# Loads, first normalisation and first projection in one program, by groups of four token tiles

**Trace summary.** One profiled execution on the slowest core, in us unless ns is written; L12 is line 12 of the kernel. 1 busy time (PEld: TensorE's weight loads), 2 busy tenths in 40 slices (PEclk: granted clock), 3 DMA queues, 4 the chain that ended last, 5 costly groups with the idle time before them and its releaser, 6 DMA issues. The chain is left out here.

```text
span 1474.2 us, 26809 instructions
## 1 busy us (share of the span) xinstructions
PE 1103.8 (75%) x7861; PEld 517.4 (35%) x7861; DVE 1143.3 (78%) x3615; ACT 910.5 (62%) x1823; POOL 460.4 (31%) x680
## 2 busy tenths in 40 slices
PE   1556666666542799995377899999999999677995
PEld 0112222222232466663254233233233332243654
DVE  4699999999988544443867899999999998377664
ACT  1699999999962244332464566666666666356453
POOL 0132333233220677775102122222222222122331
PEclk9755555555555899998598799999999999799998
DMA  1356867786638222222626111111111111400001
GB/s 57 96 124 139 152 129 139 140 147 133 117 68 235 65 80 76 78 80 96 216 97 191 59 57 53 66 54 56 63 54 59 56 54 37 115 1 1 1 15 44
DMA packets 221078, 128.95 MB, mean 87 GB/s; under 512 B 164632, under 2 KB 200600, under 8 KB 220552
## 3 DMA queue, kind: packets, MB, share of 16 engines
q1 hardware_dynamic: 200312, 100.90, 28.0%
q0 software_dynamic: 6896, 16.04, 3.4%
q10 hardware_dynamic: 13728, 10.30, 2.6%
HBM read 55.60 MB, written 37.62 MB: 63 GB/s over the span
## 5 line engine op out<-in xcount | busy, mean ns | idle before, releaser
L1863 ACT ACTIVATE qkv_made<-qkv_lower 128x1024 f32<-128x1024 f32 (+3 forms) x256 | 208.0, 872 | 105.8 <-PE qkv_lower L1679 105.8
L522 PE MATMUL a_sc<-a_k,a_q 16*128 16x512 bf16 (+3 forms) x384 | 165.4, 504 | 124.2 <-DVE a_mx L701 117.9
L1643 PE MATMUL qkv_upper<-l_k,all_y 64*128 64x512 bf16 (+3 forms) x768 | 211.8, 338 | 44.8 <-DVE qkv_mx L2057 25.3
L2053 DVE CUSTOM_DVE_ANT_0 all_y<-qkv_upper,all_mask 128x384 bf16<-128x384 f32 (+3 forms) x512 | 231.5, 485 | 9.2 <-PE qkv_upper L1643 3.0
L1909 POOL TENSOR_SCALAR_AFFINE_SELECT qkv_made<-qkv_made 128x256 f32<-128x256 f32 x256 | 102.5, 406 | 364.8 <-ACT qkv_made L1863 274.9
L701 DVE CUSTOM_DVE_ANT_0 a_rows<-a_sc,all_mask 128x1024 bf16<-128x1024 f32 (+7 forms) x256 | 191.4, 748 | 8.0 <-PE a_sc L522 7.4
L571 ACT ACTIVATE a_rows<-a_rows 128x1024 bf16<-128x1024 bf16 (+7 forms) x256 | 171.5, 670 | 24.5 <-DVE a_rows L711 24.5
L1679 PE MATMUL qkv_lower<-all_y,l_k 64*128 64x384 bf16 (+3 forms) x768 | 173.5, 330 | 6.6 <-DVE all_y L2074 0.9
L2057 DVE TENSOR_REDUCE qkv_mx<-qkv_upper 128x1 f32<-128x512 f32 x256 | 173.1, 687 | 6.8 <-PE qkv_upper L1643 6.8
L1698 PE MATMUL qkv_upper<-qkv_made,qkv_v_heads 128*32 128x384 f32 (+3 forms) x1920 | 177.5, 433 | 0.0
L580 ACT ACTIVATE a_unread<-a_rows 128x1024 bf16<-128x1024 bf16 (+7 forms) x256 | 171.1, 668 | 0.0
(11 more groups left out here) (258 smaller groups left out, 1897.1 us busy)
## 6 DMA issues: line engine op xcount, KB each, us to landing
qkv_made<-out_rows SPq DMA_DIRECT2D x16, 512.0 KB, 8.0
o_rows<-qkv_made SPq DMA_DIRECT2D x32, 256.0 KB, 2.0
l_k<-k_rows SPq DMA_DIRECT2D x60, 128.0 KB
all_y<-q_rows SPq DMA_DIRECT2D x128, 48.0 KB
a_raw<-in_gate ACTq DMA_DIRECT2D x16, 224.0 KB, 3.2
a_raw<-in_up ACTq DMA_DIRECT2D x16, 224.0 KB, 4.1
ride_wd<-in_down SPq DMA_DIRECT2D x1, 3584.0 KB, 16.9
k_rows<-qkv_parts SPq DMA_DIRECT2D x8, 384.0 KB, 3.3
```

The lines of the kernel that those rows point to most:

```text
L522: last = nc.tensor.matmul(sc[:, n % 3, lo // 512, 0:w], q_sb[32 * h:32 * h + hd, u % 2, qb * P:(qb + 1) * P], k_sb[32 * h:32 * h + hd, u % ...
L1643: nc.tensor.matmul(row[:, n % SLOTS, 0:w], q_sb[of_head, u % RING, POS[qb] * P:(POS[qb] + 1) * P], k_sb[of_head, u % RING, lo:lo + w], sta ...
L1863: nc.scalar.activation(probs[:, n % GR, lo:hi], st[:, n % 2, lo:hi], ACT.Exp).then_inc(exp_done, 1)
L2053: nc.vector.tensor_tensor_reduce(out=passed[:, n % SLOTS, 0:w], in0=tile[:, 0:w], in1=mask[:, at:at + w], scale=1.0, scalar=-3e38, op0=ALU ...
```

**Timings so far.**

| | before |
|---|---|
| time of 3 executions, us | 1476.89, 1479.54, 1479.78; median 1479.54 |
| span of the profiled execution, us | 1474.2 |
| own time of the profiled execution outside the profiler | not given; the median above stands for it |
| busy over the span: TensorE (PE), VectorE (DVE), ScalarE (ACT), GpSimd (POOL) | 75%, 78%, 62%, 31% |
| first instruction of VectorE in the normalising block | 8.90 us |
| first matmul of the projection | 35.42 us |
| first matmul of the scores | 58.73 us |
| first VectorE instruction of the attention | 59.80 us |

**Reference program.**

```python
x = x + _layernorm(_L0_attn_ref(_layernorm(x), W_qkv, b_qkv, W_out, b_out))      # 16 heads of 16
x = x + _layernorm(_L0_ffn_ref(_layernorm(x), router_w, ...))                   # 16 experts, top 4
x = x + _layernorm(_L1_attn_ref(_layernorm(x), Wq, Wk, Wv, Wf, bf, Wo))          # 32 heads of 8, forgetting
x = x + _layernorm(_L1_ffn_ref(_layernorm(x), w_gate, w_up, w_down, ...))

def _layernorm(x, axis=-1, eps=1e-05):
    m = jnp.mean(x, axis=axis, keepdims=True)
    v = jnp.var(x, axis=axis, keepdims=True)
    return (x - m) / jnp.sqrt(v + eps)

def _L0_attn_ref(x, W_qkv, b_qkv, W_out, b_out):
    qkv = x @ W_qkv + b_qkv
    q, k, v = jnp.split(qkv, 3, axis=-1)
    # per head: coef = q @ k.T / 4, causal, softmax, @ v; then @ W_out + b_out
```

**Patch.** The blocks of loading, normalising and projecting become one, `opening`. The tokens come in four transfers of four tiles each, with a semaphore for each, and the mask behind them; ScalarE's queue issues the identity and then the weights at the start. Each group of four tiles is counted, inverted, normalised, turned, copied, projected to queries, keys and values, and given its bias, with VectorE's groups interleaved by hand. The value projection gathers two tiles in one PSUM bank, so ScalarE and VectorE handle two tiles with one instruction. Normalisation goes through `Scales`, which the kernel has already for its later norms, and takes the power on GpSimd once for each group in place of once for all. Queries and keys are staged in the buffers that later hold `att` and `xT_bf`, stored for sequence 0 as soon as its two groups are done, and units 0 and 1 are loaded in the same block before the stores of sequence 1.

```diff
-def load_stage(nc, x_sb, ident_f, ident_b, mask, a):
...
-class Norm:
...
-def normalise(nc, tag, x, xT=None, ident=None, dt=None, res=None):
...
-def qkv0(nc, xT, w, b, bv, q_rows, k_rows, v_units):
...
+def opening(nc, a, x, ident_f, ident_b, mask, xT, q_rows, k_rows, q_stage, k_stage, v_units, load_unit, stored):
     hd, heads = 16, 16
     with ExitStack() as ctx:
...
+        c = Core(nc, ctx, "open")
         w_sb = c.sb("w", [P, KC, 3 * D], BF16)
         b_sb = c.sb("b", [P, 2 * KC], BF16)
         bq = c.sb("bq", [P, 2 * KC], F32)
         bv_sb = c.sb("bv", [P, D], BF16)
...
+        less = c.sb("less", [P, 2, D], BF16)
+        xn = c.sb("xn", [P, T, D], BF16)
+        half = c.sb("half", [P, T], F32)
         raw = c.sb("raw", [P, 4, 512], BF16)
...
+        vraw = c.sb("vraw", [P, 2, 2, D], BF16)
         acc = c.ps("acc", [P, 4, 512], F32)
...
+        vacc = c.ps("vacc", [P, 2, 2, D], F32)
+        turned = c.ps("turned", [P, 2, KC, GT, P], BF16)
+        of = Scales(nc, c, "n", True)
+        x_loaded = [c.sem(f"x_loaded{g}") for g in range(NG)]
...
         block = ctx.enter_context(nc.Block())
+        tokens_in = a["x"].rearrange("b (t p) d -> p (b t) d", p=P)
+        def tiles(g):
+            return range(GT * g, GT * (g + 1))
         @block.sync
         def _(sp):
...
+            for g in range(NG):
+                sp.dma_start(x[:, GT * g:GT * (g + 1), :], tokens_in[:, GT * g:GT * (g + 1), :]).then_inc(x_loaded[g], 16)
+            sp.dma_start(mask[:], a["mask"]).then_inc(mask_loaded, 16)
+            for s in range(B):
+                for ch in range(2 * KC):
+                    rows, stage = (q_rows, q_stage) if ch < KC else (k_rows, k_stage)
+                    sp.wait_ge(qk_ready, 2 * KC * (2 * s + 1) + ch + 1)
                     sp.dma_start(rows[s * D + (ch % KC) * P:s * D + (ch % KC + 1) * P, :],
...
+                                 stage[:, ch % KC, s * S:(s + 1) * S]).then_inc(stored, 16)
+                if s == 0:
+                    sp.wait_ge(stored, 16 * 2 * KC)
+                    load_unit(sp, 0)
+                    load_unit(sp, 1)
+            sp.wait_ge(mask_loaded, 16)
         @block.tensor
         def _(pe):
...
+            def turn(g):
+                if g == 0:
+                    pe.wait_ge(rounded, 1)
+                for i, t in enumerate(tiles(g)):
+                    pe.wait_ge(xn_ready, t + 1)
+                    if i == 0 and g >= 2:
+                        pe.wait_ge(xT_ready, g - 1)
                     for k in range(KC):
...
+                        last = nc.tensor.transpose(turned[:, g % 2, k, i, :], xn[:, t, k * P:(k + 1) * P], ident_b[:])
+                last.then_inc(x_turned, 1)
+            def queries_and_keys(g):
+                pe.wait_ge(xT_ready, g + 1)
+                if g == 0:
+                    pe.wait_ge(w_loaded, 48)
+                for ch in range(2 * KC):
+                    if g:
+                        pe.wait_ge(raw_ready, 2 * KC * (g - 1) + ch + 1)
+                    for k in range(KC):
+                        last = nc.tensor.matmul(acc[:, ch, :], w_sb[:, k, ch * P:(ch + 1) * P],
+                                                xT[:, k, g * 512:(g + 1) * 512], start=(k == 0), stop=(k == KC - 1))
                     last.then_inc(acc_ready, 1)
...
+            def values(g):
+                for half_ in range(2):
+                    m = 2 * g + half_
+                    if m >= 2:
+                        pe.wait_ge(vraw_ready, m - 1)
+                    for i in range(2):
+                        t = 2 * m + i
+                        for k in range(KC):
+                            last = nc.tensor.matmul(vacc[:, m % 2, i, :], xT[:, k, t * P:(t + 1) * P],
+                                                    w_sb[:, k, 2 * D:3 * D], start=(k == 0), stop=(k == KC - 1))
+                    last.then_inc(v_acc, 1)
+            turn(0)
+            queries_and_keys(0)
+            values(0)
+            for g in range(1, NG):
+                turn(g)
+                queries_and_keys(g)
+                values(g)
         @block.scalar
         def _(act):
...
+            act.dma_start(ident_f[:], a["identity"]).then_inc(ident_loaded, 16)
+            act.dma_start(w_sb[:], a["w_qkv"].rearrange("(k p) n -> p k n", p=P)).then_inc(w_loaded, 16)
+            act.dma_start(b_sb[:], a["b_qkv"][0:2 * D].rearrange("(c p) -> p c", p=P), allow_slow_non_contiguous=True
+                          ).then_inc(w_loaded, 16)
+            act.dma_start(bv_sb[:], a["b_v"][0:1, :].broadcast_to([P, D])).then_inc(w_loaded, 16)
+            act.wait_ge(ident_loaded, 16)
+            nc.scalar.copy(ident_b[:], ident_f[:]).then_inc(rounded, 1)
+            def copy_x(g):
+                act.wait_ge(x_turned, g + 1)
+                nc.scalar.copy(xT[:, :, g * 512:(g + 1) * 512], turned[:, g % 2].rearrange("p k i n -> p k (i n)")).then_inc(xT_ready, 1)
+            def round_qk(g):
+                for ch in range(2 * KC):
+                    act.wait_ge(acc_ready, 2 * KC * g + ch + 1)
+                    if g:
+                        act.wait_ge(qk_ready, 2 * KC * (g - 1) + ch + 1)
+                    nc.scalar.mul(raw[:, ch, :], acc[:, ch, :], 0.25 if ch < KC else 1.0).then_inc(raw_ready, 1)
+            def round_v(m):
+                act.wait_ge(v_acc, m + 1)
+                if m >= 2:
+                    act.wait_ge(v_ready, m - 1)
+                nc.scalar.copy(vraw[:, m % 2], vacc[:, m % 2]).then_inc(vraw_ready, 1)
+            copy_x(0)
+            for g in range(NG):
+                round_qk(g)
+                if g + 1 < NG:
+                    copy_x(g + 1)
+                round_v(2 * g)
+                round_v(2 * g + 1)
+        @block.gpsimd
+        def _(pool):
+            nc.gpsimd.memset(half[:], 0.5).then_inc(half_set, 1)
+            pool.wait_ge(half_set, 1)
+            for g in range(NG):
+                of.root(pool, g, half)
         @block.vector
         def _(dve):
...
+            def count(g):
+                dve.wait_ge(x_loaded[g], 16)
+                for t in tiles(g):
+                    of.count(t, x[:, t, :])
+            def normalise(g):
+                of.invert(dve, g)
+                dve.wait_ge(of.inv_ready, g + 1)
+                for t in range(GT * g, GT * (g + 1) + 1):
+                    if t < GT * (g + 1):
+                        if t >= 2:
+                            dve.wait_ge(xn_ready, t - 1)
+                        nc.vector.tensor_scalar(less[:, t % 2], x[:, t, :], of.mean[:, t:t + 1], None, ALU.subtract
+                                                ).then_inc(less_done, 1)
+                    if t > GT * g:
+                        dve.wait_ge(less_done, t)
+                        nc.vector.tensor_scalar(xn[:, t - 1, :], less[:, (t - 1) % 2], of.inv[:, t - 1:t], None, ALU.mult
+                                                ).then_inc(xn_ready, 1)
+            def bias_qk(g):
+                for ch in range(2 * KC):
+                    stage = q_stage if ch < KC else k_stage
+                    dve.wait_ge(raw_ready, 2 * KC * g + ch + 1)
+                    nc.vector.tensor_scalar(stage[:, ch % KC, g * 512:(g + 1) * 512], raw[:, ch, :], bq[:, ch:ch + 1],
+                                            None, ALU.add).then_inc(qk_ready, 1)
+            def bias_v(m):
+                t = 2 * m
+                u0 = (t // TB) * (heads // 2)
+                dve.wait_ge(vraw_ready, m + 1)
+                nc.vector.tensor_tensor(
+                    out=v_units[:, u0:u0 + heads // 2, t % TB:t % TB + 2, :],
+                    in0=vraw[:, m % 2].rearrange("p t (u d) -> p u t d", d=2 * hd),
+                    in1=bv_sb[:, :].rearrange("p (u d) -> p u d", d=2 * hd).unsqueeze(2).broadcast_to([P, heads // 2, 2, 2 * hd]),
+                    op=ALU.add).then_inc(v_ready, 1)
+            count(0)
+            of.spread(dve, 0)
+            count(1)
+            normalise(0)
+            of.spread(dve, 1)
+            dve.wait_ge(w_loaded, 48)
             nc.vector.tensor_scalar(bq[:, 0:KC], b_sb[:, 0:KC], 0.25, None, ALU.mult).then_inc(bias_ready, 1)
             nc.vector.tensor_copy(bq[:, KC:2 * KC], b_sb[:, KC:2 * KC]).then_inc(bias_ready, 1)
+            count(2)
             dve.wait_ge(bias_ready, 2)
...
+            normalise(1)
+            of.spread(dve, 2)
+            bias_qk(0)
+            bias_v(0)
+            bias_v(1)
+            count(3)
+            normalise(2)
+            of.spread(dve, 3)
+            bias_qk(1)
+            bias_v(2)
+            bias_v(3)
+            normalise(3)
+            bias_qk(2)
+            bias_v(4)
+            bias_v(5)
+            bias_qk(3)
+            bias_v(6)
+            bias_v(7)
+            dve.wait_ge(v_ready, 2 * NG)
 RING = 4
...
 LAG = 8
-def rounded_attention(nc, units, hd, q_rows, k_rows, v_units, att, mask, ident_b, middle, gate, up, wparts):
```

(120 more changed lines are left out.)

5 lines of the change are left out of this document (removed).

**Effect.** Change in run time: -1.5%.

| | before | after |
|---|---|---|
| median time, us | 1478.22 (1476.56 to 1479.78, 4 runs) | 1455.50 (1453.73 to 1458.38, 4 runs) |
| ratio, 95% interval | | 0.9847 [0.9835, 0.9859], so 22.6 us less (20.8 to 24.4) |
| span of the profiled execution, us | 1474.2 | 1453.9 (its time 1455.7) |
| first VectorE instruction of the block that normalises, us | 8.90 | 4.26 |
| first VectorE instruction of the attention, us | 59.80 | 34.41 |

A forecast was written before the change was run, and what follows sets the result against it. VectorE was taken to bound the attention. The block ends at about 4.5 + 29.5 + 6 = 40 us, the attention starts at 41.5 instead of 59.80, and 1479.5 - 18.3 gives 1461 us, range 1454 to 1467.

The forecast's parts named there:

- the earlier start: Attention's first VectorE instruction: forecast to move from 59.80 us to 41.5 us, saving 18.3 us.
- the bound: Attention: VectorE busy 297.95 us of 300, so an earlier start moves everything behind it forward by the same amount.
- The fear that TensorE's clock would give the whole gain back: Grouped block or a later block bound by TensorE: its clock is lost, time 1484 us; slower by over 0.2%: chance 0.02.
- the wait of 6.4 us for the first queries and keys: Before the attention: VectorE's 6.4 us wait for the first units is removed, as they now land inside the block.
- The arrival of the tokens: Front of the opening: 8.90 us before VectorE's first instruction shrink to the first quarter's arrival, say 4.5 us.
- VectorE's work: New block: 15.04 and 10.35 us stay, some 4 us are added, about 29.5 us in all; VectorE is its busiest engine.
- the small operations of four groups: VectorE in the new block: four groups in place of one add some 4 us of small operations.
- Waits within the block: New block: 3 us of waits at the front and 3 us at the end, for the last group's TensorE and ScalarE passage.
- From the block's end for VectorE to the attention's first instruction: Between blocks: the new block ends at about 40 us and the attention's VectorE starts 1.5 us later, at 41.5 us.

**Why the prediction was right, and which terms were not.**

- **Forecast and measured.** 1461 us was forecast, with 1454 to 1467 as the range, and 1455.50 us was measured. The path was right: one block, transfers asked for early, an earlier start of an attention bound by VectorE. The size of the earlier start was not: 18.3 us was forecast and 25.4 us measured. That the time still fell inside the range is in part luck: had all of the 25.4 us reached it, 1478.22 us would have become 1452.8, below the range, and 1479.5, from which the forecast was made, 1454.1, at its edge.
- **The main cause.** The first VectorE instruction of the attention moved from 59.80 us to 34.41 us, and of these 25.4 us some 22.6 us reached the measured time (1478.22 to 1455.50 us, ratio 0.9847 [0.9835, 0.9859]). It has three parts, read as a chain of kernels by the attention's start (one profiled execution each). With the blocks as before and every transfer asked for early (weights, mask, first units) it was 48.64 us, 11.2 us earlier, and the kernel 9.9 us faster. With one block as well, the tokens by quarters and the values by two tiles, but VectorE in the order of stages, it was 40.14 us, another 8.5 us. VectorE's interleaving by groups gave the last 5.7 us, to 34.41 us. In the time the three are 9.9, 7.7 and 5.0 us (ratios 0.9933, 0.9881 and 0.9847 of 1478.22). So neither transfers nor overlap alone is the cause. The middle part was not taken apart by further kernels, but the traces show where it lies. With three blocks VectorE waited 3.1 us for GpSimd's power, 2.6 us to enter the projection's block and 1.5 us for the projection's first result; in one block with groups of four tiles all three waits are gone. It also began 4.4 us earlier, of which 2.9 us went into waits for later quarters of the tokens. Against these stand 2.1 us more of waits for ScalarE's copies of the values.
- **What was said of the bound was right.** The prediction had read that VectorE sets the pace in the attention (297.95 of 300 us busy), so that an earlier start moves everything behind it. After the change it is 273.54 of 275 us, and all five variants of the opening shifted the time the same way as they shifted the attention's start. The fear that TensorE's clock would give the whole gain back did not come true: the granted clock read 1.00 in the opening and 0.50 in the attention both times, and 0.98 in both for the experts' loop. In the stages behind it the two profiles have 0.79 and 0.77, 0.97 and 0.97, 0.91 and 0.90, before and after; whether that cost anything is not shown.
- **The unit loads.** The prediction had taken the wait of 6.4 us for the first queries and keys (units 0 and 1) as removed, with 1.5 us left from the block's end to the attention, so that the loads were worth 4.9 us. With these loads put back alone into the attention's block the start moved by 6.1 us, to 40.48 us, and 5.8 us of the time saved were gone. One issue that took 2.17 us instead of 0.42 is part of that; its reason is open. The Trainium skill says the same in general (DMA: Bandwidth & Descriptors, Rules for kernel authors): to overlap DMA with compute, issue the transfer early and wait on its semaphore late; here the trace agrees, with the loads issued from 26.86 us and VectorE at work until 32.34 us.
- **The arrival of the tokens.** It was put at 4.5 us and measured 4.26. With the tokens in one transfer VectorE started at 8.05 us, the attention 3.35 us later than with quarters, and the time was 2.2 us longer, which is not clear of the noise. The quarters pay for themselves only at the front: the last ones land later than a whole transfer does (with VectorE in the order of stages it waited until 10.08 us for the third).
- **The term that was mis-sized: VectorE's work.** The prediction took the 15.04 and 10.35 us of before and added some 4 us for the small operations of four groups, 29.5 us in all. Measured were 24.00 us, less than before and 5.5 us less than forecast. Two things were wrong in the term: the small operations cost less than 4 us, and the rest did not stay as it was. The small operations overlap in the trace:

```profile
5.98 0.17 DVE L726 CAST open_n_var<-open_n_mv 128x4 bf16<-128x4 f32 x1
6.06 0.16 DVE L727 CAST open_n_mean<-open_n_mv 128x4 bf16<-128x4 f32 x1
6.18 0.17 DVE L729 TENSOR_SCALAR open_n_vare<-open_n_var 128x4 bf16<-128x4 bf16 x1
6.26 0.17 DVE L731 TENSOR_SCALAR open_n_less<-open_n_mean 128x4 f32<-128x4 bf16 x1
6.33 1.40 DVE L717 BATCH_NORM_STATS2 open_n_stats<-all_x 128x6 f32<-128x256 bf16 x4
```

  Four of them take 0.35 us (5.98 to 6.33) and not the 0.67 us of their durations. From the group's first aggregate at 5.59 us it is 0.74 us for each group of four tiles, about 3.0 us in all, where the kernel before took 1.6 us for all 16 tiles (14.15 to 15.79 us). With the four reciprocals the groups thus cost some 1.6 us more than before, an estimate from these starts, and not 4. The Trainium skill (VectorE: DVE Perf Modes, The DRAIN you can't avoid) has the next operation wait until the pipe is empty and adds that one that is not held starts earlier; these starts, 0.07 to 0.12 us apart at 0.17 us each, are the second case. On the other side one instruction for two tiles of values is cheaper than two for one each: 8 of 425 ns, 3.4 us in all, in place of 16 of 292 ns, 4.5 us. The prediction had counted the values at their old price. The same 16 bias instructions of queries and keys were busy for 4.8 us instead of 5.7: most now stand back to back, where before each waited for ScalarE. And the 32 normalising instructions took 7.6 us instead of 8.4.

```profile
L350 DVE TENSOR_SCALAR qkv_qk<-qkv_raw,qkv_bq 128x512 bf16<-128x512 bf16 x16 | 5.7, 353 | 5.4 <-ACT qkv_raw L334 4.0
L355 DVE TENSOR_TENSOR l_v_units<-qkv_vraw,qkv_bv 128x256 bf16<-128x256 bf16 x16 | 4.5, 292 | 2.3 <-ACT qkv_vraw L339 2.3
...
L266 DVE TENSOR_TENSOR l_v_units<-open_vraw,open_bv 128x512 bf16<-128x512 bf16 x8 | 3.4, 425 | 3.0 <-ACT open_vraw L216 2.5
```

- **Smaller terms.** Waits within the block were put at 6 us and measured 4.14 (28.14 - 24.00), of which 2.5 us are for ScalarE's copies of the values. From the block's end for VectorE to the attention's first instruction it was 2.01 us for 1.5, because VectorE was not the last to leave: behind the eight loads of the units, one of whose issues took 1.34 us, SyncE's queue issued the last stores until 33.30 us, 0.96 us after VectorE's end. In the kernel with the tokens in one transfer all these issues took 0.33 to 0.42 us, the queue and VectorE both ended at 36.59 us, and the attention followed after 1.17 us. So the one long issue, 0.92 us longer than its neighbours, accounts for the difference. Together: 4.26 + 24.00 + 4.14 + 2.01 = 34.41 us, where the forecast had 41.5 us, and the saving at the attention was 25.4 us for 18.3.
- **What did not arrive.** 25.4 us earlier at the attention became 20.3 us in the two profiled spans and 22.6 us (20.8 to 24.4) in the times. From the attention's start to the end of the span there were 1414.4 us before and 1419.5 after, and in kernels with other openings and the same work behind them 1413.5 (three blocks, weights early), 1417.7 (three blocks, every transfer early), 1417.9 (units in the attention), 1417.5 (VectorE in the order of stages) and 1417.7 (tokens in one transfer). Between the two profiled spans the 5 us are spread: 0.6 us in the attention with what follows it, 0.6 up to the experts' loop, 1.7 in the loop, 1.0 up to the second attention, 0.5 in it and 0.7 behind. It does not go with the new block, as one kernel with the old blocks has it (1417.7) and another has not (1413.5). Single executions of one kernel differ by 3 to 7 us, but chance alone explains it badly: the five kernels whose attention starts at 48.64 us or earlier all have 1417.5 us or more, the two that start later 1414.4 and less, and each of the six changed kernels gained 1.1 to 2.8 us less in its median than its attention's start moved. What is tied to the earlier start was not found.

**What to carry to other kernels.**

Where blocks follow each other at the head of a kernel whose next stage is bound by one engine, find that stage's first instruction and list what stands before it: transfers asked for too late, the busiest engine's work, its waits. Ask for every transfer early, but put in front what the first instruction needs: weights and biases asked for at the start, beside the tokens and the mask, let VectorE begin 1.5 us later. Look also at the queue that issues the transfers: a block ends with its last engine, and here that was SyncE's queue with its stores, 0.96 us behind VectorE. Cost a row of small independent instructions by the distance of their starts in a timeline, not by the sum of their durations.

**What the runs showed of the hardware.**

- The granted clock's column read 1.00 in the opening throughout, but TensorE was slower at its start: 8 matmuls of 512 columns took 3.26 us in the first group and 1.90 us in each later one. TensorE had stood idle until 8.67 us, and had turned the first four tiles before that group.

```profile
11.32 3.26 PE L167 MATMUL open_acc<-l_xT,open_w 128*128 128x512 bf16 x8 [1.10 <-ACT l_xT L203]
...
17.00 1.90 PE L167 MATMUL open_acc<-l_xT,open_w 128*128 128x512 bf16 x8 [1.10 <-ACT l_xT L203]
```

```profile
11.72 0.15 PEld L167 LDWEIGHTS open_acc<-l_xT,open_w 128*128 128x128 bf16 x1 [0.28 <-issue]
12.15 0.15 PEld L167 LDWEIGHTS open_acc<-l_xT,open_w 128*128 128x128 bf16 x1 [0.28 <-issue]
```

  The weight loads of the first group start 0.43 us apart, which is 512 columns at 1.2 GHz, the lower of the two levels. The Trainium skill (TensorE: Matmul & The Clock Gate, Wait — 56ns, not 53.3ns?) has a start-to-start time of 426.7 ns for 512 columns when cold and 215.7 ns when warm; the trace agrees with the first, and has 0.24 us on average for the second. A clock column can thus be wrong for a short stretch; the matmuls' own distance is the check. VectorE did not wait for the first queries and keys, but 1.68 us for the first values behind them; how much of that the slower matmuls caused was not tried.
- Issues of the same 32 KB loads on SyncE's queue mostly took 0.33 to 0.42 us, but single ones 1.34 us (after the change, at 29.55 us), 1.89 us (three blocks, every transfer early) and 2.17 us (units loaded in the attention, at 34.15 us). A second queue that issues at the same time does not explain it: ScalarE's did so beside the 2.17 us, but not beside the 1.34 and the 1.89 us, and in the kernel before it issued beside loads that stayed short.

```profile
53.88 0.44 ACTq L592 DMA_DIRECT2D a_raw<-in_gate  x1
54.27 0.41 SPq L493 DMA_DIRECT2D a_k<-k_rows  x1
54.35 0.49 ACTq L592 DMA_DIRECT2D a_raw<-in_up  x1
54.73 0.41 SPq L492 DMA_DIRECT2D a_q<-q_rows  x1
```
